# Layer 0 of a four-layer graph network: maxima read from PSUM, products ordered by kind

### Which function is being tuned?

```python
alpha = a_src[src] + a_dst[dst]
alpha = jnp.where(alpha >= 0, alpha, NEG_SLOPE * alpha)
m = jax.ops.segment_max(alpha, dst, num_segments=n)
ex = jnp.exp(alpha - m[dst])
denom = jax.ops.segment_sum(ex, dst, num_segments=n)
alpha = ex / denom[dst]
msg = h[src] * alpha[..., None]
out = jax.ops.segment_sum(msg, dst, num_segments=n).reshape(n, HC) + bias
```

### What does the change do?

TensorE turns the scores of all four heads at once into seven banks of PSUM (ASP), in the order in which the scan reads them, and the first scan reads them there instead of from a copy in SBUF. The turned maxima of the four heads get two banks each (MAXP), and the maximum with ADAS reads them there and writes MT; FIRST is turned into the first head's banks once those are read, and the product with it reads it there. The operations that lead to the exponential's argument come first, the addition and the leaky step on AS move into the waits for turned values, and the product with FIRST comes after the argument. In the second loop the fifteen products of a group go by kind: five of the messages, five of the sums of the exponentials, five of the degrees.

```diff
+        ASP = carve(WIDE, 0, SG, HEADS, P)
+        MAXP = [WIDE[:, n * 1024:n * 1024 + SPAD] for n in range(HEADS)]
+        FIRSTP = MAXP[0]
...
-            for hd in range(HEADS):
-                if hd >= 2:
-                    pe.wait_ge(ev("as_row_copied"), hd - 1)
-                for g in range(SG):
-                    last = pe.transpose(WIDE[:, (hd % 2) * 1024 + g * P:(hd % 2) * 1024 + (g + 1) * P],
-                                        AS[:, g * P:(g + 1) * P, hd], ident[:, :])
-                last.then_inc(ev("as_row"), 1)
+            for g in range(SG):
+                for hd in range(HEADS):
+                    last = pe.transpose(ASP[:, g, hd, :], AS[:, g * P:(g + 1) * P, hd], ident[:, :])
+            last.then_inc(ev("as_row"), 1)
...
             for n in range(HEADS + 1):
-                if n >= 2:
-                    pe.wait_ge(ev("max_copied"), n - 1)
+                if n == HEADS:
+                    pe.wait_ge(ev("max_copied"), 1)
                 for g in range(SG):
                     in_ = VT[:, g, n, :] if n < HEADS else FIRST[:, g, :]
-                    last = pe.transpose(WIDE[:, (n % 2) * 1024 + g * P:(n % 2) * 1024 + (g + 1) * P], in_, ident[:, :])
+                    last = pe.transpose(MAXP[n % HEADS][:, g * P:(g + 1) * P], in_, ident[:, :])
...
                 for k in range(GROUP):
-                    q = g * GROUP + k
-                    t = bass.ds(ts[k], 1)
-                    pe.matmul(NODES[:, t, :].rearrange("p a b -> p (a b)"), OH0[:, g, k, :], GX[:, q, :],
+                    pe.matmul(NODES[:, bass.ds(ts[k], 1), :].rearrange("p a b -> p (a b)"), OH0[:, g, k, :],
+                              GX[:, g * GROUP + k, :], start=False, stop=False, skip_group_check=True)
+                for k in range(GROUP):
+                    pe.matmul(EXTP[:, bass.ds(ts[k], 1), :].rearrange("p a b -> p (a b)"), OHB[:, g, k, :],
+                              EXB[:, bass.ds(i * LRING + g * GROUP + k, 1), :].rearrange("p a b -> p (a b)"),
                               start=False, stop=False, skip_group_check=True)
-                    pe.matmul(EXTP[:, t, :].rearrange("p a b -> p (a b)"), OHB[:, g, k, :],
-                              EXB[:, bass.ds(i * LRING + q, 1), :].rearrange("p a b -> p (a b)"),
-                              start=False, stop=False, skip_group_check=True)
+                for k in range(GROUP):
                     last = pe.matmul(DEGP, LOA0[:, g, k, :], HIA0[:, g, k, :], start=False, stop=False,
                                      skip_group_check=True)
...
-            for hd in range(HEADS):
-                v.wait_ge(ev("as_row"), hd + 1)
-                b = (hd % 2) * 1024
-                last = v.tensor_copy(VT[:, :, hd, :], WIDE[:, b:b + SPAD].rearrange("p (g l) -> p g l", l=P))
-                last.then_inc(ev("as_row_copied"), 1)
-            v.wait_ge(ev("as_row_copied"), HEADS)
+            v.wait_ge(ev("as_row"), 1)
             flat = SPAD * HEADS
-            link(v.tensor_tensor_scan(ACCB[:, 0:flat], T12[:, flat:2 * flat], T12[:, 0:flat], -BIG, ALU.add, ALU.max))
+            link(v.tensor_tensor_scan(ACCB[:, 0:flat], T12[:, flat:2 * flat], WIDE[:, 0:flat], -BIG, ALU.add, ALU.max))
...
             made("carries_made")
+            link(tt(AS, AS, ADAS[:, :, 0:4], ALU.add))
             v.wait_ge(ev("carries_turned"), 1)
...
             made("max_made")
-            for n in range(HEADS + 1):
+            link(leaky(AS, AS))
+            for n in range(HEADS):
                 v.wait_ge(ev("max_turned"), n + 1)
-                b = (n % 2) * 1024
-                dst = MT[:, :, n] if n < HEADS else FIRSTC
-                link(v.tensor_copy(dst, WIDE[:, b:b + SPAD]))
+                link(tt(MT[:, :, n], MAXP[n], ADAS[:, :, 4 + n], ALU.max))
                 v.sem_inc(ev("max_copied"), 1)
-
-            link(tt(MT, MT, ADAS[:, :, 4:8], ALU.max))
-            link(tt(EXF[:, :, 4:8], MT, FIRSTC.unsqueeze(2).broadcast_to([P, SPAD, HEADS]), ALU.mult))
-            link(tt(AS, AS, ADAS[:, :, 0:4], ALU.add))
-            link(leaky(AS, AS))
-            link(tt(MT, MT, ADAS[:, :, 0:4], ALU.add))
-            link(leaky(MT, MT))
-            link(tt(EXF[:, :, 0:4], AS, MT, ALU.subtract))
+            v.wait_ge(ev("max_turned"), HEADS + 1)
+            link(tt(EXF[:, :, 0:4], MT, ADAS[:, :, 0:4], ALU.add))
+            link(leaky(EXF[:, :, 0:4], EXF[:, :, 0:4]))
+            link(tt(EXF[:, :, 0:4], AS, EXF[:, :, 0:4], ALU.subtract))
             made("ex_argument")
+            link(tt(EXF[:, :, 4:8], MT, FIRSTP.unsqueeze(2).broadcast_to([P, SPAD, HEADS]), ALU.mult))
+            v.sem_inc(ev("max_copied"), 1)
```

More of the change, by code:

```diff
@@ L167, in gnn_stack @@
         MT = carve(ACCB, 0, SPAD, HEADS)
-        FIRSTC = T12[:, SPAD * 4:SPAD * 5]
         R_FM, R_LM, R_FD, R_LD, R_LINK, R_W = [ARENA[0:HEADS, SPAD * (12 + k):SPAD * (13 + k)] for k in (1, 2, 3, 4, 5, 8)]
```

### What did one profiled run look like?

The page is one execution under the profiler, slowest core; times in us unless marked ns, Lnnn a source line. Parts: engine busy times, 40 slices in busy tenths (PEclk is TensorE's granted clock), DMA queues, the critical chain, the costliest instruction groups (busy, mean ns, idle before and its releaser), DMA issues.

```text
span 5316.3 us, 123910 instructions
## 1 busy us (share of the span) xinstructions
PE 3928.3 (74%) x24043; PEld 2950.7 (56%) x24044; DVE 3691.0 (69%) x13504; ACT 2015.5 (38%) x6701; POOL 3793.1 (71%) x3352
## 2 busy tenths in 40 slices
PE   4666289996577777775777777777774888888884
PEld 3666178885455555553555555555553555555553
DVE  6888988888455555556655555555555899999886
ACT  2333022221111111113666566666563355555553
POOL 4666877773577777772888888888884677777771
PEclk7555555555555555556888888888886999999997
DMA  6777266663433333330443344434344555555551
GB/s 136 215 215 215 70 183 195 193 195 104 131 78 78 79 78 79 78 78 16 36 36 36 35 35 36 36 36 35 35 36 85 152 140 140 140 140 141 140 140 36
DMA packets 400177, 539.55 MB, mean 101 GB/s; under 512 B 87426, under 2 KB 277196, under 8 KB 400097
## 3 DMA queue, kind: packets, MB, share of 16 engines
q0 software_dynamic: 213152, 301.19, 29.9%
q1 hardware_dynamic: 138993, 128.44, 8.2%
q10 hardware_dynamic: 47952, 109.14, 6.6%
HBM read 409.82 MB, written 128.64 MB: 101 GB/s over the span
## 4 chain that ended last, share of the span: by engine, by line
POOL 34%; DMA 24%; issue 19%; DVE 10%; PE 8%; ACT 3%; SPq 1%; DVEq 1%; ACTq 0%; POOLq 0%
POOL ACCB L521 14%; DMA acc_dram<-GR,ARENA 13%; POOL GR L513 13%; POOL acc_dram L530 5%; DMA ARENA<-p_dram,SRCI 4%; DMA g_dram<-GR 3%; DMA GR<-h_dram,SRCI 2%; PE WIDE L791 2%; DVE ARENA L1110 2%; POOL ARENA L547 2%; PE WIDE L773 2%; DVE ARENA L1689 1%; ACT GR L877 1%; PE WIDE L835 1%; DVE T L1110 1%
## 5 line engine op out<-in xcount | busy, mean ns | idle before, releaser
L530 POOL DMA_INDIRECT acc_dram<-GR,ARENA x830 | 1283.3, 1546 | 349.0 <-ACT GR L877 226.2
L513 POOL DMA_INDIRECT GR<-h_dram,SRCI x830 | 871.1, 1050 | 332.9 <-issue 239.4
L547 POOL DMA_INDIRECT ARENA<-p_dram,SRCI x830 | 818.2, 986 | 283.6 <-issue 181.9
L521 POOL DMA_INDIRECT ACCB<-h_dram,SRCI x830 | 793.1, 956 | 274.8 <-issue 252.0
L720 PE MATMUL WIDE<-ACCB 128*128 128x128 f32 x1660 | 607.7, 486 | 285.5 <-DMA ACCB<-h_dram,SRCI 222.4
L877 ACT ACTIVATE ACCB<-WIDE (+2 forms) x1666 | 640.4, 384 | 362.5 <-PE WIDE L848 329.2
L791 PE MATMUL WIDE<-ACCB 128*128 128x128 f32 x3320 | 596.6, 309 | 234.6 <-issue 234.6
L791 PEld LDWEIGHTS WIDE<-ACCB 128*128 128x128 f32 x3320 | 542.3, 220 | 390.7 <-issue 283.3
L835 PE MATMUL WIDE<-W1es,GR 128*128 128x320 f32 x1660 | 622.7, 458 | 120.2 <-DVE ARENA L1110 104.4
L1582 DVE SCALAR_TENSOR_TENSOR ACCB<-WIDE,ARENA,ACCB 128x128 f32<-128x128 f32 x1660 | 568.6, 350 | 193.6 <-ACT ACCB L1018 161.3
L1114 DVE TENSOR_SCALAR ACCB<-iotab,DLC 128x128 f32<-128x128 bf16 (+1 forms) x1665 | 417.4, 286 | 302.2 <-PE WIDE L720 301.6
(11 more groups left out here) (324 smaller groups left out, 6751.8 us busy)
## 6 DMA issues: line engine op xcount, KB each, us to landing
T<-pairs_dram ACTq DMA_DIRECT2D x167, 320.0 KB
g_dram<-GR SPq DMA_DIRECT2D x166, 320.0 KB
ACCB<-g_dram ACTq DMA_DIRECT2D x166, 320.0 KB
ARENA<-src_rows_dram SPq DMA_DIRECT2D x166, 160.0 KB, 3.2
GR<-h_dram,SRCI POOLq DMA_INDIRECT x830
ACCB<-h_dram,SRCI POOLq DMA_INDIRECT x830, 2.5
acc_dram<-GR,ARENA POOLq DMA_INDIRECT x830
ARENA<-p_dram,SRCI POOLq DMA_INDIRECT x830
```

Of the source, the lines that this page charges most:

```text
L513: pool.indirect_dma_start(GR[:, q, :], None, h_dram[:, :], row_of(j)).then_inc(landed[q], 16)
L521: pool.indirect_dma_start(GX[:, q, :], None, h_dram[:, :], row_of(j)).then_inc(l1_landed[q], 16)
L530: pool.indirect_dma_start(acc_dram[q % NACC][:, :], bass.IndirectOffsetOnAxis(ap=SCI[:, j:j + 1], axis=0), GR[:, q, :], None, compute_op=A ...
L547: pool.indirect_dma_start(HC3[:, j % RING3, :], None, p_dram[:, :], bass.IndirectOffsetOnAxis(ap=SRCI[:, j:j + 1], axis=0)).then_inc(lande ...
```

### What were the times without the change?

| | us |
|---|---|
| median of 3 runs | 5320.04 (5319.66 to 5322.53) |
| the profiled execution | 5318.16 |
| its span | 5316.3 |
| PE busy | 3928.3 (74%) |
| DVE busy | 3691.0 (69%) |
| POOL busy | 3793.1 (71%) |
| ACT busy | 2015.5 (38%) |

### Faster or slower?

The kernel needs nearly the same time, 0.23% less.

The changed kernel took 5308.66 us (median of 9 runs, 5303.89 to 5315.33) against 5321.59 us before (median of 9); the ratio is 0.9977, 95% interval 0.9967 to 0.9987, which is 12 us less. The forecast was 5308 us, range 5299 to 5317.

What follows compares the result with a forecast made beforehand. The prediction took GpSimd's gathers, up to the last one, to bound the end of layer 0's sums. From 5320 us it took 13 us for freed gathers and less crowded loads, added 1 us for slowed stores: 5308 us, range 5299 to 5317.

Steps and rivals of the forecast that it cites:

- The path: At the end of layer 0's sums: the waits run through GpSimd's gathers, issued nearly without a gap, not TensorE or VectorE.
- the earlier start and the order: Second loop: starting the sums earlier or a faster order of products on TensorE mostly buys a longer wait for the last gather.
- 13.3 us off the three operations: Gathers no longer held up under first scan, maximum and product with FIRST: GpSimd gains 7.2 + 3.4 + 2.7 us.
- 1.4 us given back: An addition and a leaky step that move into waits hold up a gather anew, costing about 1.4 us.
- denser loads that slow the gathers: Products by kind let TensorE pull loads faster; traffic slows stores that the gathers' ring waits for; counted as 1 us.
- a loss of 30 us: If 250 gathers wait for slowed stores, some 0.12 us each, the time is 5338 us; slower was given 0.07.
- loads that crowd each other less: Behind the last gather: loads that wait for gathers crowd each other less, perhaps 1 us more off.

### Why was the prediction right?

**The main cause.** The kernel gained 12 us because three operations of VectorE (the first scan, the maximum, the product with FIRST) took one operand from PSUM instead of SBUF, and so no longer held up GpSimd's gathers, whose last one set the end of layer 0's sums; and because TensorE, which in the kernel before ended those sums as late as the gathers did, was relieved by the same change. With those three reading SBUF again, and all else as changed, the time was 5322.25 us, that of the kernel before (ratio 1.0006, interval 0.9997 to 1.0015). The Trainium skill, "SBUF — State Buffer", section "Who interferes with whom", says that a DVE instruction with two SBUF inputs contends with a GpSimd instruction that reads SBUF. The traces agree for these gathers, which read their row numbers from SBUF: 8.14 us for one under the scan with both operands in SBUF, 0.94 us with one in PSUM.

**The path.** The forecast took the gathers, not VectorE's chain nor TensorE, as what ends layer 0's sums, and expected that starting the sums earlier, or ordering the products by kind, mostly buys a longer wait for the last gather. For this change that held. With the gathers held up, the shorter chain and the order by kind together gained nothing (5322.25 us). With the gathers freed, either of the two could be given back: with nine copies from PSUM that nobody reads put back, so that VectorE's stretch was as long as before (131.70 us against 132.13), the kernel still took 5310.91 us, ratio 0.9979; with the products back in the old order it took 5310.14 us, ratio 0.9979.

But the forecast missed that TensorE was as late as the gathers. In the kernel before, TensorE was done with all earlier groups only 0.29 us before the last group's products could begin:

```profile
1265.20 1.10 DVE L1110 TENSOR_TENSOR ACCB<-ACCB,ARENA 128x128 f32<-128x128 f32 x5 [6.05 <-DMA ACCB<-g_dram]
...
1266.55 0.79 PE L677 MATMUL WIDE<-ACCB 128*128 128x128 f32 x2 [0.29 <-DVE ACCB L1110]
```

From 900 us on it had waited 10.0 us in all, never over 0.7 us at a time. With the old order put back alone, TensorE needed as long from the end of the straight stretch to the end of the sums as before the change (594.96 us against 594.37), and it, not the last gather, ended them; there the time fell because the loop began earlier. So freed gathers alone, with the old order and the old length of the chain, would by these traces have gained next to nothing (estimate from the 0.29 us); no such kernel was run. That the forecast gave the earlier start and the order no worth did not show in the time, since the change had both and either was enough: that part was luck.

**The size of the hold.** The forecast was 13.3 us off the three operations and 1.4 us given back by the operations moved into waits, 12 us in all. GpSimd's time for the 58 gathers of the stretch fell from 114.75 to 100.88 us, 13.9 us. The 1.4 us given back did not show: an addition and a leaky step alone in a wait held a gather for 3.73 and 3.75 us, hardly more than the 3.62 us that each took in a row of such operations.

**What it cost.** The forecast put 1 us on denser loads that slow the gathers, and named a loss of 30 us as the way to a slower kernel. A gather behind the stretch went from 1.285 to 1.293 us, 3.3 us in all. The runs show that it comes from the order of the products: GpSimd's waits for a store in the second loop were 3.2 us before, 4.3 us with the old order put back, and 9.5 to 11.6 us in all four kernels with the products by kind. It was not 30 us, since a faster order on TensorE hardly made the second loop faster. From 680 to 1000 us TensorE's busy time fell from 309.21 to 254.53 us, but VectorE was busy for 272.13 us before and 277.62 us after, and the float32 products, ten records a group, went from 899 to 923: a group took 3.56 us (320 / 89.9) and then 3.47 us (320 / 92.3). In these 320 us TensorE waited 43.4 us for ScalarE's conversion of the one-hot matrices, where it had been 6.9 us. So TensorE's own time no longer set the pace of a group; whether VectorE, ScalarE or the loads did was not tested.

**Behind the last gather.** 1 us was forecast, by loads that crowd each other less; the sums ended 17.1 us behind it instead of 18.4, so 1.3 us. The size is right, but not by that reason: the last load took 7.31 us instead of 7.48, while the last group's products, now by kind, took 2.80 us (1257.59 to 1260.39) instead of 3.54 us (1266.55 to 1270.09).

**The sum.** 13.9 - 3.3 + 1.3 = 11.9 us by these parts; the ratio gives 12 us. The parts were mis-sized by 2 us each in opposite directions, and the sum was right within 1 us, in part by luck. The two traces do not settle it to a microsecond: they are executions of 5318.16 and 5308.66 us, 9.5 us apart, and the last gather went out only 8.5 us earlier (1251.73 to 1243.26), since the gathers ahead of the stretch, whose code is the same, took some 2 us more in the one after (466.22 us for 328 gathers, 460.39 us for 325 before).

**What stays open.** The three operations were put back into SBUF together, not one by one. In the trace before, the scan held its gather for 7.2 us, the maximum for 3.4 and the product for 2.7; that the time divides in this way is argued from the trace, not run. Nor was a kernel run with both the old order and the old length of the chain and the gathers freed. That of the order by kind and the earlier start at least one is needed to keep the gain is argued from the traces: TensorE 0.29 us ahead of the last gather's messages before, and 1.0 us behind them with the old order put back alone (the messages ready at 1256.77 us, their products from 1257.79 us on).

### What carries over to other kernels?

Where GpSimd's gathers set the pace, look in the timeline for gathers that take several times their usual time, and at what VectorE does meanwhile; an operand that TensorE has put in PSUM anyway is best read there, not only to save the copy but because the operation then leaves the gathers alone. Before an edit is priced by one engine's gain, see how close the next engine is at the end of the stage. Here TensorE was idle for only 0.29 us before the last group's products could begin, so by the traces 14 us off GpSimd could be worth 12 only because the same change also took 14 us off VectorE's chain and 55 us off TensorE's 309 us in a stretch of 320; without the freed gathers those two together were worth nothing. To tell such causes apart, put the held-up time back without the length, and the length without the held-up time. And try the supposed cause alone in the kernel before, which was not done here: two parts of which either can be taken away without loss may still not both be taken away.

### What did the runs show that was not expected?

Not only operations with two operands in SBUF hold up a gather. Timeline after, around the conversion to bfloat16 that follows the product with FIRST:

```profile
647.58 2.03 DVE L1386 CAST ARENA<-ARENA 128x3584 bf16<-128x3584 f32 x1
647.88 2.54 POOL L515 DMA_INDIRECT GR<-h_dram,SRCI  x1 [0.30 <-issue]
```

This cast reads one operand from SBUF, runs at twice the pace of the others (3584 elements in 2.03 us, where an addition of as many took 3.89 us), and its gather took 2.54 us. A float32 operation on one SBUF operand at the slow pace held up nothing:

```profile
550.72 3.89 DVE L1114 TENSOR_SCALAR T<-ARENA 128x3584 f32<-128x3584 f32 x1
551.67 0.94 POOL L515 DMA_INDIRECT GR<-h_dram,SRCI  x1 [0.30 <-issue]
```

The same section of the Trainium skill's "SBUF — State Buffer" counts a cast among the operations that can enter a faster mode and then contend with GpSimd, and says that one with at most one SBUF input outside that mode does not; both rows agree.

TensorE's order mattered more than was thought, for its own time. The fifteen products of a group took 2.76 us by kind (901.54 to 904.30 us, from the first record's start to the last one's end below) and about 3.3 us slot by slot, at the same granted clock of 0.50, the lower of the two levels (1.2 GHz). Timeline of TensorE after:

```profile
901.54 2.49 PE L674 MATMUL WIDE<-ACCB 128*128 128x128 f32 x10 [0.69 <-ACT ACCB L876]
903.83 0.34 PE L677 MATMUL WIDE<-ARENA,T 128*128 x5
904.01 0.29 PE L681 MATMUL WIDE<-T 128*128 128x25 bf16 x5
```

Before, a slot's three products began 0.66 us ahead of the next slot's (899.68 to 900.34), five slots in 3.3 us:

```profile
899.68 0.77 PE L677 MATMUL WIDE<-ACCB 128*128 128x128 f32 x2
900.24 0.23 PE L679 MATMUL WIDE<-ARENA,T 128*128 x1
900.32 0.18 PE L682 MATMUL WIDE<-T 128*128 128x25 bf16 x1
900.34 0.77 PE L677 MATMUL WIDE<-ACCB 128*128 128x128 f32 x2
```

From the start of a float32 product (two records) to the next product it took 0.56 us there (899.68 to 900.24); by kind, five of them take 2.29 us (901.54 to 903.83), 0.46 us each.
